# Fillers ahead of the projections, a first share of four heads scattered early, row modulations inside the row-max ramp, FFN weights loaded by GpSimd: an adaLN transformer block on 8 cores

## The chip, the cores and the metric

One Trainium2 chip, all 8 cores. Each core works alone on half of the queries of one of 4 batches (both halves compute the first attention for all 512 tokens of their batch, so no core waits for another). The metric is the device time of one execution in microseconds (us), that of the slowest core. Two versions are compared by runs on the same chip.

## The reference, cut to what matters

```python
mod = (silu(c) @ wmod).reshape(B, 6, 1, C)          # sa, ca, ga, sb, cb, gb; B = 4, C = 256
ga, gb = sign * max(abs, 0.25)
h = layernorm(x) * (1 + ca) + sa                     # x is (4, 512, 256) f32
x = x + ga * attention16(h, W_attn, W_proj)          # causal, 16 heads of 16 channels
h = layernorm(x) * (1 + cb) + sb
x = x + gb * ffn(h)    # RMS norm, a second causal 16-head attention that only modulates
                       # a low-rank term of the gate, silu gate * up, 1024 wide, down, residual
```

## The kernel before

**Order of the work.** The stages are: layernorm statistics of x, the column modulations sa and ca (16 matmuls of one column, L1025), 8 transposes of the normalized x (L1033), the query and key projections (24 matmuls, L902), the values (24 matmuls, L913), the row modulations ga, gb, sb, cb (`row_modulations`, 8 matmul records, L1014), the first attention, projection and norms, the second projections, the second attention with the FFN's matmuls in between, and the down projection. Every engine runs its own list of instructions in the order written, and waits on semaphores by hand-written counts.

**Precision by parts.** Weights and activations are split in a high and a low part (ScalarE rounds, VectorE or GpSimd subtracts). Queries and keys come out of the projection banks `QK1` (four, f = 0 to 3: queries and keys of heads 0 to 7, then of heads 8 to 15), and are cut in three bf16 parts: ScalarE the high part (L575), VectorE the rest, the middle and the low part (`split`, L722, L725, L727). `scatter` (L388 to L394) then moves these parts by DMA, from 128 partitions to the 96-row layout of `qp` and `kp` in which a head is one matmul: 12 DMAs of 128 KB for each 8 heads, 24 in all. SyncE (SP) issues those of high parts and of the queries' middle part (8 for each 8 heads), GpSimd (POOL) the others (4 for each 8 heads).

**The first attention.** Eight groups of two heads. For a group PE computes the scores once for the row maxima (5 steps, L931), VectorE reduces each (`row_max`, L735), PE turns the 8 columns of maxima (L938), VectorE writes them as two rows (`max_rows`, L745 and L747), and SP sends the rows to partitions 96 and 97 of `qp` (`maxima`, L413): the second computation of the scores (`scores_for_probs`, L966 and L969) subtracts the maximum in the same matmul. ScalarE exponentiates (L594), PE multiplies by the values (L985), VectorE divides (`quotients`). `items` is the list of 48 row-max steps and turns; the three banks `MAX` let PE run up to three items ahead of VectorE. `before[n]` is the number of items that PE does ahead of probability step n; ahead of step 0 it is the turn of group 0 and seven more ("the ramp"), each followed by one filler matmul (`keep_warm`, bf16, 128x512). At n >= 3 step n waits for exponential n - 2.

**Fillers.** 19 of them stand ahead of the column modulations.

**SP's queue.** x, c, wcols, wqk1, wv1, masks, ones, wrows, wproj, wqk2, wv2, win (1 MB), then the scatters of the first attention, three small loads, `maxima` 0, wup (1 MB), `maxima` 1, `b_raw`, `maxima` 2, wdown (1 MB), `maxima` 3 to 7.

**ScalarE.** Rounds wqk1, then wv1 (L602), then writes h (L609), high parts, values, and copies the row modulations to `mod_row` (L614 to L617) ahead of the first seven pieces of the second stage's weights (L631): wqk2 (2), wv2 (1), win (4). Only then come the exponentials, with the four wup pieces behind steps 4, 6, 8 and 10 and the four of wdown (L645) behind steps 32 to 38.

**GpSimd**, behind its scatters: the gates on `mod_row` (L504 to L512), `wproj`'s scaling (L516), `a_laid` (L521, waits for the three small loads), the low parts of all second-stage weights (L531, L539), the scaling of wdown (L546) and its low parts (L551).

## Time and profile before

| what | value |
|---|---|
| time, median of 3 runs (lowest, highest) | 161.83 us (160.35, 162.56) |
| the profiled execution's own time | 159.74 us |
| its span on the slowest core (core 7) | 157.9 us |
| spans of the 8 cores | 153.2 to 157.9 us |
| PE, DVE, ACT, POOL busy on core 7 | 86%, 63%, 46%, 39% |

The span runs from a core's first to its last instruction; the own time has 1.84 us more. PE is TensorE, PEld its weight loads, DVE VectorE, ACT ScalarE, POOL GpSimd, SPq the DMA issues of SyncE. L902 is line 902 of the kernel before. Matmuls are pipelined, so a modelled duration of one is longer than its distance to the next. All times below are us from the first instruction of the core.

### The profile page before, as it was taken

Reading aid. Unit: us, or ns where it says so; the run is one execution under the profiler, and the core shown is the slowest. Engines: PE = TensorE matmul, PEld = TensorE weight load, DVE = VectorE, ACT = ScalarE, POOL = GpSimd, SP = SyncE. Lnnn points to the kernel's source line nnn. Section 1 sums busy time; section 2 is a strip of 40 time slices with the busy share of each in tenths; the row PEclk is TensorE's granted clock in tenths of the full one; section 3 lists DMA queues with packets and bytes.
Section 4 is the critical chain, followed back from the end, with each engine's and each line's share of the span. In section 5 each row is a group of like instructions: output and inputs, shape, how many; then the busy total and the mean of one; then the engine's idle time right before and its main releaser. Section 6 shows DMA issues by size and latency. Waiting matters only on the chain.

```text
span 157.9 us, 2960 instructions; the slowest of 8 cores (153.2 to 157.9 us)
## 1 busy us (share of the span) xinstructions
PE 136.0 (86%) x1061; PEld 85.8 (54%) x1061; DVE 99.7 (63%) x332; ACT 73.4 (46%) x142; POOL 62.3 (39%) x75
## 2 busy tenths in 40 slices
PE   7874999688919978968989968998999999999792
PEld 2363796212505344433545715898877867663691
DVE  2456196299956489988404777690989564326661
ACT  3028234720626566545593086434124547544730
POOL 7034056999975351993075242159500000000000
PEclk9995599999985799999999999999999999999999
DMA  3999978990646200000000000179400000200001
GB/s 94 240 264 329 343 211 242 254 209 8 227 107 192 78 1 3 3 1 7 1 0 4 0 0 0 33 219 229 120 1 5 5 1 5 67 6 0 0 0 66
DMA packets 11697, 14.12 MB, mean 89 GB/s; under 512 B 2306, under 2 KB 9602, under 8 KB 11682
## 3 DMA queue, kind: packets, MB, share of 16 engines
q1 hardware_dynamic: 10946, 11.97, 27.0%
q0 software_dynamic: 736, 1.97, 4.6%
q8 instruction: 8, 0.13, 0.3%
q14 instruction: 7, 0.06, 0.1%
HBM read 7.82 MB, written 0.26 MB: 51 GB/s over the span
## 4 chain that ended last, share of the span: by engine, by line
PE 57%; DVE 16%; DMA 13%; ACT 5%; issue 4%; SPq 2%; POOL 1%; DVEq 0%; ACTq 0%
PE bank L902 16%; PE bank L985 10%; PE bank L966 8%; PE bank L931 7%; DVE bank L735 7%; DMA wv_whole<-in_wv_t 6%; DMA kp<-probs 4%; PE bank L1195 4%; DMA qp<-mrow 4%; PE bank L969 3%; PE bank L913 2%; PE bank L1154 2%; ACT probs L594 1%; PE bank L1057 1%; DVE ot L755 1%
## 5 line engine op out<-in xcount | busy, mean ns | idle before, releaser
L594 ACT ACTIVATE probs<-bank 128x512 f32<-128x512 f32 x60 | 34.1, 601 | 27.7 <-PE bank L969 27.4
L735 DVE CUSTOM_DVE_ANT_0 bank<-bank,past_all 128x384 f32<-128x384 f32 (+2 forms) x64 | 29.5, 513 | 10.4 <-PE bank L931 10.2
L920 PE MATMUL bank<-ones_bf 128*128 128x512 bf16 x71 | 22.0, 417 | 4.0 <-DVE mcol L735 2.1
L966 PE MATMUL bank<-qp,kp 98*128 98x384 bf16 (+2 forms) x64 | 17.6, 319 | 3.6 <-DMA qp<-mrow 3.0
L931 PE MATMUL bank<-kp,qp 96*128 96x384 bf16 (+2 forms) x64 | 16.5, 320 | 4.9 <-DVE mcol L735 3.2
L969 PE MATMUL bank<-future,ident_bf 128*128 128x128 bf16 (+1 forms) x128 | 20.1, 211 | 0.0
L735 DVE CUSTOM_DVE_ANT_0 bank<-bank,past_own 128x512 f32<-128x512 f32 (+3 forms) x32 | 14.7, 519 | 7.5 <-PE bank L931 7.5
L985 PE MATMUL bank<-probs,vaug 128*32 128x256 f32 (+5 forms) x256 | 17.6, 387 | 0.0
L902 PE MATMUL bank<-h_t,wqk 128*128 128x512 f32 (+1 forms) x48 | 12.5, 426 | 2.1 <-ACT h_t L609 2.0
L931 PEld LDWEIGHTS bank<-kp,qp 96*128 96x128 bf16 x64 | 5.0, 101 | 16.8 <-DVE mcol L735 9.9
L969 PEld LDWEIGHTS bank<-future,ident_bf 128*128 128x128 bf16 x128 | 12.7, 101 | 2.1 <-issue 0.9
L755 DVE STREAM_TRANSPOSE ot<-bank 128x512 f32<-128x512 f32 (+1 forms) x8 | 4.6, 579 | 14.4 <-PE bank L985 14.4
L920 PEld LDWEIGHTS bank<-ones_bf 128*128 128x128 bf16 x71 | 7.2, 105 | 11.8 <-issue 3.0
L735 DVE DVE_READ_ACCUMULATOR2_ANT mcol<- 128x1 f32 x96 | 13.0, 135 | 0.0
L902 PEld LDWEIGHTS bank<-h_t,wqk 128*128 128x128 f32 x48 | 9.8, 227 | 4.7 <-DVE wv L813 2.2
L966 PEld LDWEIGHTS bank<-qp,kp 98*128 98x128 bf16 x64 | 6.6, 103 | 8.9 <-DMA qp<-mrow 3.3
L985 PEld LDWEIGHTS bank<-probs,vaug 128*32 128x32 f32 x256 | 6.3, 110 | 6.8 <-issue 3.5
L966 PE MATMUL bank<-qp_own,kp 98*128 98x256 bf16 (+3 forms) x64 | 8.8, 235 | 0.0
L551 POOL TENSOR_TENSOR wdown_lo<-wdown,wdown_hi 128x512 fp32r<-128x512 f32 x4 | 5.1, 1272 | 7.5 <-ACT wdown_hi L645 7.5
L722 DVE TENSOR_TENSOR probs<-bank,probs 128x512 f32<-128x512 f32 (+1 forms) x8 | 4.9, 617 | 4.7 <-ACT probs L575 4.7
L575 ACT CAST probs<-bank 128x512 bf16<-128x512 f32 (+1 forms) x8 | 4.3, 533 | 7.4 <-PE bank L902 7.2
L966 PEld LDWEIGHTS bank<-qp_own,kp 98*128 98x128 bf16 x64 | 6.0, 98 | 2.8 <-issue 2.1
(142 smaller groups left out, 252.3 us busy)
## 6 DMA issues: line engine op xcount, KB each, us to landing
kp<-probs SPq DMA_DIRECT2D x12, 128.0 KB, 4.2
kp<-probs POOLq DMA_DIRECT2D x12, 128.0 KB, 3.9
qp<-probs SPq DMA_DIRECT2D x10, 128.0 KB, 4.2
wqk_whole<-in_wqk_t SPq DMA_DIRECT2D x2, 512.0 KB, 9.4
wrow_sb<-in_wrows SPq DMA_DIRECT2D x1, 1024.0 KB, 11.8
win_whole<-in_win_t SPq DMA_DIRECT2D x1, 1024.0 KB, 12.2
wup_whole<-in_wup_t SPq DMA_DIRECT2D x1, 1024.0 KB, 8.0
wdown<-in_wdown_t SPq DMA_DIRECT2D x1, 1024.0 KB, 6.5
```

The costliest lines, as they stand in the source:

```text
L551: pool.tensor_tensor(wdown_lo[:, at, :], wdown[:, at, :], f32(wdown_hi[:, at, :]), ALU.subtract).then_inc(wdown_ready, 1)
L594: act.activation(probs[:, n % RING, :], bank[2 + n % 3][:, :], ACT.Exp, scale=SCALE).then_inc(A.exp_done, 1)
L722: dve.tensor_tensor(rest(f)[:, 0:width], banks[f][:, 0:width], part(f, 0)[:, 0:width], ALU.subtract).then_inc(A.rest_ready, 1)
L735: ins = dve.tensor_tensor_reduce(seen, seen, past[:, T - width:T], 1.0, NEG, ALU.add, ALU.max, mcol[:, g % 2, place:place + 1])
L755: dve.transpose(o.rearrange("p b c -> p (b c)"), PV[u % 2][:, 0:A.queries]).then_inc(A.pv_read, 1)
L902: mm = pe.matmul(to, w[:, w_part, k, cols], src(x_part, k), start=((x_part, w_part, k) == (0, 0, 0)), stop=(last and n_part == len(parts) ...
L920: pe.matmul(to[:, :], ones_bf[:, :], ones_bf[:, :].unsqueeze(1).to_broadcast([P, T // P, P]), start=True, stop=True)
L931: mm = pe.matmul(MAX[i % 3][row:row + rows, at:at + width], queries(A)[0:KROWS, h, q:q + rows], kp[0:KROWS, h, 0:width], start=True, stop= ...
L966: pe.matmul(to[:, at:at + A.queries - q], kp[0:KROWS + MROWS, h, kb * P:(kb + 1) * P], queries(A)[0:KROWS + MROWS, h, q:A.queries], start= ...
L969: mm = pe.matmul(to[:, at:at + A.per_tile], ident_bf[:, :], future[:, 0:A.per_tile], start=False, stop=True)
L985: mm = pe.matmul(PV[u % 2][row:row + 2 * HD, q:A.queries], vaug[:, kb, h, :], probs[:, n % RING, at:at + A.queries - q], start=(kb == 0), ...
L1195: mm = pe.matmul(DOWN[q][:, 0:C], act_part[:, f, q * P:(q + 1) * P], w[:, f, :], start=(first_use and f == 0 and w is wdown_hi), stop=last)
```

## The change

- `FRONT_WARM = (26, 4, 8)`: 26 fillers ahead of the column modulations in place of 19, 4 behind them, 8 behind the transposes.
- The row modulations leave their place behind the values. They go, one (half, k) at a time, behind row-max items 1, 3, 5 and 7 of the ramp, into banks 2 and 3 (`ROWS`). The ramp's fillers come only after item 7. ScalarE copies them to `mod_row` behind three weight pieces; probability steps 0 and 1 wait for that, since they write the same banks.
- The rows of the first attention's first query and key weights are reordered so that heads 0 to 3 and 4 to 7 lie on alternate partitions. Scatters now come in shares: heads 0 to 3 and heads 4 to 7 (12 DMAs of 64 KB each), heads 8 to 15 (12 of 128 KB). Of the first share SP issues high parts alone and GpSimd the rest (6 and 6). SP issues the last three of share 2 behind `maxima` 0.
- win, wup and wdown are issued by GpSimd, behind its scatters. The three small loads are issued behind `maxima` 1.
- ScalarE rounds wv1 behind h instead of ahead of it, and VectorE takes wv1's low part behind h's.

The diff, its lines of context left out:

```diff
@@ -40,19 +40,19 @@
-EARLY_PIECES, PIECE_START = 7, 4
+SOON_PIECES, EARLY_PIECES, PIECE_START = 3, 7, 4
...
-WARM_ITEMS, NORM_WARM = (42, 46), (2, 4)
+FRONT_WARM, ROW_ITEMS, WARM_ITEMS, NORM_WARM = (26, 4, 8), (1, 3, 5, 7), (42, 46), (2, 4)
...
-SCATTERS = sum(n < 2 for n in Q_PART) + K_PART.count(0)
-SOFT_SCATTERS = 2 * TERMS - SCATTERS
+HARD, SOFT = ((0, 0), (0, 1), (1, 0)), ((0, 2), (1, 1), (1, 2))
+HARD_SOON, SOFT_SOON = ((0, 0), (1, 0)), ((0, 1), (0, 2), (1, 1), (1, 2))
...
@@ -133,8 +133,14 @@
-        self.scattered = [sem(f"{name}_scattered{c}") for c in range(KC)]
-        self.soft_scattered = [sem(f"{name}_soft_scattered{c}") for c in range(KC)]
+        count = lambda plan: 16 * sum((Q_PART, K_PART)[which].count(n) for which, n in plan)
+        self.shares = [(0, 0, UH), (0, 1, UH), (1, 0, HC)] if self.whole else [(0, 0, HC), (1, 0, HC)]
+        self.share_of = (0, 1, 2, 2) if self.whole else (0, 0, 1, 1)
+        self.plans = [(HARD_SOON, SOFT_SOON) if self.whole and n == 0 else (HARD, SOFT) for n in range(len(self.shares))]
+        self.scattered = [sem(f"{name}_scattered{n}") for n in range(len(self.shares))]
+        self.soft_scattered = [sem(f"{name}_soft_scattered{n}") for n in range(len(self.shares))]
+        self.hard_count = [count(hard) for hard, _ in self.plans]
+        self.soft_count = [count(soft) for _, soft in self.plans]
...
@@ -288,7 +294,7 @@
-        QK1, V1 = bank[2:6], bank[6:8]
+        QK1, V1, ROWS = bank[2:6], bank[6:8], bank[2:4]
...
@@ -385,24 +391,25 @@
-        def scatter(eng, A, f, n):
-            dst, parts, width = ((queries(A), Q_PART, A.queries), (kp, K_PART, T))[f % 2]
+        def scatter(eng, A, share, which, n):
+            chunk, first_row, heads = A.shares[share]
+            dst, parts, width = ((queries(A), Q_PART, A.queries), (kp, K_PART, T))[which]
+            landed = (A.scattered, A.soft_scattered)[eng is nc.gpsimd][share]
+            at = chunk * HC + first_row * heads
...
-                    eng.dma_start(dst[t:KROWS:TERMS, f // 2 * HC:(f // 2 + 1) * HC, 0:width],
-                                  part(f, n)[:, 0:width]).then_inc((A.scattered, A.soft_scattered)[eng is nc.gpsimd][f // 2], 16)
+                    eng.dma_start(dst[t:KROWS:TERMS, at:at + heads, 0:width],
+                                  part(2 * chunk + which, n)[first_row:P:HC // heads, 0:width]).then_inc(landed, 16)
...
-            def scatters(A):
-                for f in (0, 2):
-                    for g, n in ((f, 0), (f, 1), (f + 1, 0)):
-                        sp.wait_ge((A.hi_ready, A.mid_ready)[n], g + 1)
-                        scatter(sp, A, g, n)
+            def scatters(A, share, which, n):
+                sp.wait_ge((A.hi_ready, A.mid_ready)[n], 2 * A.shares[share][0] + which + 1)
+                scatter(sp, A, share, which, n)
...
@@ -430,23 +437,28 @@
-            sp.dma_start(win_whole[:, :, :], by_rows(win_t)).then_inc(win_landed, 16)
-            scatters(first)
+            for which, n in HARD_SOON:
+                scatters(first, 0, which, n)
+            for which, n in HARD:
+                scatters(first, 1, which, n)
+            for which, n in HARD[0:2]:
+                scatters(first, 2, which, n)
+            maxima(first, 0)
+            scatters(first, 2, *HARD[2])
+            maxima(first, 1)
...
-            maxima(first, 0)
-            sp.dma_start(wup_whole[:, :, :], by_rows(wup_t)).then_inc(wup_landed, 16)
-            maxima(first, 1)
...
-            sp.dma_start(wdown[:, :, :], by_rows(wdown_t)).then_inc(wdown_landed, 16)
...
-            scatters(second)
+            for share in range(KC):
+                for which, n in HARD:
+                    scatters(second, share, which, n)
...
@@ -482,10 +494,10 @@
-                for f in (0, 2):
-                    for g, n in ((f, 2), (f + 1, 1), (f + 1, 2)):
-                        pool.wait_ge((A.mid_ready, A.lo_ready)[n - 1], g + 1)
-                        scatter(pool, A, g, n)
+                for share, (chunk, _, _) in enumerate(A.shares):
+                    for which, n in A.plans[share][1]:
+                        pool.wait_ge((A.mid_ready, A.lo_ready)[n - 1], 2 * chunk + which + 1)
+                        scatter(pool, A, share, which, n)
...
@@ -497,6 +509,8 @@
+            for dst, src, landed in ((win_whole, win_t, win_landed), (wup_whole, wup_t, wup_landed), (wdown, wdown_t, wdown_landed)):
+                pool.dma_start(dst[:, :, :], src.rearrange("(k p) n -> p k n", p=P)).then_inc(landed, 16)
...
@@ -585,9 +599,9 @@
-                        for c in range(KC):
-                            act.wait_ge(A.scattered[c], 16 * SCATTERS)
-                            act.wait_ge(A.soft_scattered[c], 16 * SOFT_SCATTERS)
+                        for share in range(len(A.shares)):
+                            act.wait_ge(A.scattered[share], A.hard_count[share])
+                            act.wait_ge(A.soft_scattered[share], A.soft_count[share])
...
@@ -598,8 +612,6 @@
-            act.wait_ge(wv1_landed, 16)
-            act.copy(wv1[:, 0, :, :], wv1_whole[:, :, :]).then_inc(w1_hi_ready, 1)
...
@@ -608,14 +620,10 @@
+            act.wait_ge(wv1_landed, 16)
+            act.copy(wv1[:, 0, :, :], wv1_whole[:, :, :]).then_inc(w1_hi_ready, 1)
...
-            act.wait_ge(rows_full, 1)
-            act.copy(mod_row[:, 0:2 * C], MAX[0][:, :]).then_inc(rows_read, 1)
-            act.wait_ge(rows_full, 2)
-            act.copy(mod_row[:, SB], MAX[1][:, 0:C])
-            act.activation(mod_row[:, CB], MAX[1][:, C:2 * C], ACT.Identity, bias=1.0).then_inc(rows_read, 1)
...
@@ -630,7 +638,15 @@
-            for n in range(EARLY_PIECES):
+            for n in range(SOON_PIECES):
+                round_piece(n)
+            act.wait_ge(rows_full, 1)
+            act.copy(mod_row[:, 0:2 * C], ROWS[0][:, :]).then_inc(rows_read, 1)
+            act.wait_ge(rows_full, 2)
+            act.copy(mod_row[:, SB], ROWS[1][:, 0:C])
+            act.activation(mod_row[:, CB], ROWS[1][:, C:2 * C], ACT.Identity, bias=1.0).then_inc(rows_read, 1)
+            for n in range(SOON_PIECES, EARLY_PIECES):
...
@@ -808,13 +824,14 @@
-            for n, (w, whole) in enumerate(((wqk1, wqk1_whole), (wv1, wv1_whole))):
-                dve.wait_ge(w1_hi_ready, n + 1)
-                dve.tensor_tensor(w[:, 1, :, :], whole[:, :, :], f32(w[:, 0, :, :]), ALU.subtract).then_inc(w1_ready, 1)
+            dve.wait_ge(w1_hi_ready, 1)
+            dve.tensor_tensor(wqk1[:, 1, :, :], wqk1_whole[:, :, :], f32(wqk1[:, 0, :, :]), ALU.subtract).then_inc(w1_ready, 1)
...
+            dve.wait_ge(w1_hi_ready, 2)
+            dve.tensor_tensor(wv1[:, 1, :, :], wv1_whole[:, :, :], f32(wv1[:, 0, :, :]), ALU.subtract).then_inc(w1_ready, 1)
...
@@ -922,10 +939,11 @@
-                if heads[0] % HC == 0 or m == 0:
-                    pe.wait_ge(A.scattered[heads[0] // HC], 16 * SCATTERS)
-                    pe.wait_ge(A.soft_scattered[heads[0] // HC], 16 * SOFT_SCATTERS)
+                if heads[0] % UH == 0:
+                    share = A.share_of[heads[0] // UH]
+                    pe.wait_ge(A.scattered[share], A.hard_count[share])
+                    pe.wait_ge(A.soft_scattered[share], A.soft_count[share])
...
@@ -942,7 +960,7 @@
-                        pe.wait_ge(rows_read, i + 1)
+                        pe.wait_ge(sa_ca_ready, 1)
...
@@ -957,6 +975,9 @@
+                if n < 2 and A.whole:
+                    pe.wait_ge(rows_read, n + 1)
...
@@ -1003,21 +1024,27 @@
-            def row_modulations(half):
+            def row_modulation(half, k):
...
-                if half == 0:
-                    pe.wait_ge(sa_ca_ready, 1)
-                for k in range(KC):
-                    mm = pe.matmul(MAX[half][:, :], c_rep[:, k, :], wrow_sb[:, k, half * T:(half + 1) * T], start=(k == 0),
-                                   stop=(k == KC - 1))
-                mm.then_inc(rows_full, 1)
+                pe.wait_ge(first.hi_ready, half + 1)
+                pe.wait_ge(first.rest_ready, half + 1)
+                mm = pe.matmul(ROWS[half][:, :], c_rep[:, k, :], wrow_sb[:, k, half * T:(half + 1) * T], start=(k == 0),
+                               stop=(k == KC - 1))
+                if k == KC - 1:
+                    mm.then_inc(rows_full, 1)
+            def ramp_rows(i):
+                if i in ROW_ITEMS:
+                    row_modulation(*divmod(ROW_ITEMS.index(i), KC))
+                elif i > ROW_ITEMS[-1]:
+                    keep_warm(PV[1], 1)
...
-            keep_warm(bank[2], 19)
+            keep_warm(bank[2], FRONT_WARM[0])
...
@@ -1025,6 +1052,7 @@
+            keep_warm(bank[2], FRONT_WARM[1])
...
@@ -1032,7 +1060,7 @@
+            keep_warm(bank[2], FRONT_WARM[2])
...
@@ -1046,8 +1074,6 @@
-            row_modulations(0)
-            row_modulations(1)
...
@@ -1070,7 +1096,7 @@
-            attention(first, lambda i: keep_warm(PV[1], 1), while_landing)
+            attention(first, ramp_rows, while_landing)
...
@@ -1221,9 +1247,13 @@
-    def query_key(wq, wk):
+    def query_key(wq, wk, first_shares):
...
+        if first_shares == 2:
+            for w in (q, k):
+                w[0] = w[0].reshape(HD, 2, UH, C).transpose(0, 2, 1, 3).reshape(P, C)
...
@@ -1248,9 +1278,9 @@
-        "wqk1_t": query_key(w_attn[0:C], w_attn[C:2 * C]), "wv1_t": by_input(w_attn[2 * C:3 * C]),
+        "wqk1_t": query_key(w_attn[0:C], w_attn[C:2 * C], 2), "wv1_t": by_input(w_attn[2 * C:3 * C]),
...
-        "wqk2_t": query_key(L0_ffn_Wq, L0_ffn_Wk), "wv2_t": by_input(L0_ffn_Wv),
+        "wqk2_t": query_key(L0_ffn_Wq, L0_ffn_Wk, 1), "wv2_t": by_input(L0_ffn_Wv),
...
```

## Rows read from the trace of the kernel before

**Rows 1.** Spans and mean granted clock of the cores.
```profile
core 0: 156.2 us, clock 0.956
...
core 6: 153.2 us, clock 0.967
core 7: 157.9 us, clock 0.957
```

**Rows 2.** Core 7 by microsecond: window, length, PE, PEld, DVE, ACT, POOL busy (instructions), granted clock, DMA share, GB/s.
```profile
12.00:13.00 1.00, 0.02 (x1) 0.00 (x0) 1.00 (x2) 1.00 (x2) 0.57 (x1) 0.67 1.02 342
...
19.00:20.00 1.00, 1.00 (x6) 0.82 (x5) 0.69 (x2) 0.81 (x2) 0.00 (x0) 0.92 0.68 280
...
46.00:47.00 1.00, 0.00 (x0) 0.00 (x0) 0.00 (x0) 0.62 (x1) 0.14 (x1) 0.73 0.19 33
```

**Rows 3.** Timeline of PE, core 7: start, length, line, what, count [idle before <-releaser].
```profile
0.99 6.49 PE L920 MATMUL bank<-ones_bf 128*128 128x512 bf16 x19 [0.99 <-POOL ones_bf L464]
7.99 1.95 PE L1025 MATMUL bank<-c_silu,wcol_sb 128*128 128x1 f32 x16 [0.52 <-DMA wcol_sb<-in_wcols]
10.71 1.31 PE L1033 MATMUL bank<-ident,xh 128*128 128x128 f32 x8 [0.77 <-DVE xh L806]
14.01 8.11 PE L902 MATMUL bank<-h_t,wqk 128*128 128x512 f32 x24 [1.99 <-ACT h_t L609]
...
24.83 3.59 PE L1014 MATMUL bank<-wrow_sb,c_rep 128*128 128x512 f32 x8
29.94 0.38 PE L931 MATMUL bank<-kp,qp 96*128 96x512 bf16 x1 [1.52 <-DMA kp<-probs]
```

**Rows 4.** The chain that ended last, core 7: start, length, what.
```profile
23.75 5.96 DMA kp<-probs
...
41.44 5.55 DMA qp<-mrow
```

**Rows 5.** Timeline of DVE, core 7, the splits.
```profile
19.27 0.69 DVE L722 TENSOR_TENSOR probs<-bank,probs 128x512 f32<-128x512 f32 x1 [3.27 <-ACT probs L575]
...
25.82 0.69 DVE L727 TENSOR_TENSOR probs<-probs 128x512 bf16<-128x512 f32 x1
```

**Rows 6.** Timeline of the DMA issues of SP and POOL, core 7.
```profile
19.27 3.15 SPq L393 DMA_DIRECT2D qp<-probs  x5
...
22.52 1.59 POOL L393 DMA_DIRECT2D kp<-probs  x3 [0.19 <-issue]
...
40.77 1.30 SPq L413 DMA_DIRECT2D qp<-mrow  x2
```

**Rows 7.** DMA issues by name: count, KB each, median us from issue to landing.
```profile
win_whole<-in_win_t SPq DMA_DIRECT2D x1, 1024.0 KB, 12.2
...
qp_own<-probs POOLq DMA_DIRECT2D x2, 64.0 KB, 2.8
```

**Rows 8.** The first, second and last of eight row writes (DVE L745), core 7.
```profile
36.09 0.27 DVE L745 TENSOR_SCALAR mrow<-bank 8x128 bf16<-8x128 f32 x1
40.16 0.27 DVE L745 TENSOR_SCALAR mrow<-bank 8x128 bf16<-8x128 f32 x1
...
75.56 0.28 DVE L745 TENSOR_SCALAR mrow<-bank 8x128 bf16<-8x128 f32 x1 [1.14 <-PE bank L938]
```

**Rows 9.** The first and the last of them, core 6.
```profile
35.54 0.28 DVE L745 TENSOR_SCALAR mrow<-bank 8x128 bf16<-8x128 f32 x1
...
70.57 0.28 DVE L745 TENSOR_SCALAR mrow<-bank 8x128 bf16<-8x128 f32 x1 [1.14 <-PE bank L938]
```

**Rows 10.** Timeline of ACT, core 7: weight pieces of win, then the first exponentials.
```profile
30.55 2.18 ACT L631 CAST win<-win_whole 128x512 fp32r<-128x512 f32 x4
40.58 2.36 ACT L594 ACTIVATE probs<-bank 128x512 f32<-128x512 f32 x4 [7.84 <-PE bank L969]
```

**Rows 11.** Timeline of POOL, core 7: its wait for ACT late in the attention.
```profile
79.48 1.27 POOL L551 TENSOR_TENSOR wdown_lo<-wdown,wdown_hi 128x512 fp32r<-128x512 f32 x1 [6.85 <-ACT wdown_hi L645]
```

**Rows 12.** The column modulations in the timeline of PE, core 0.
```profile
9.96 2.72 PE L1025 MATMUL bank<-c_silu,wcol_sb 128*128 128x1 f32 x16 [3.17 <-DMA wcol_sb<-in_wcols]
```

## The prediction, made before the change was run

> **What bounds the kernel now.** I read the list of cores first. The slowest of this execution, core 7, spans 157.9 us, but core 6 does the same work in 153.2 and core 0 in 156.2 [rows 1]. The time is the worst of eight, so a saving on core 7 alone gives at most what the next core leaves.
>
> Then the chain of waits and the timelines up to the first attention. The clock by windows of 1 us shows two falls of TensorE from 2.4 to 1.2 GHz on core 7, at 12.3 us and at 46.5 us, the first over at about 19.2 [rows 2]. Ahead of the first PE did 19 fillers until 7.48, the column modulations until 9.94, transposes until 12.0, and nothing until 14.01, when the 24 query and key matmuls began; they took 8.11 us [rows 3]. Behind them VectorE splits until 26.51 [rows 5], while the DMAs carry the scatters; the first row-max matmul waits for a `kp` scatter that took 5.96 us to land [rows 4] and runs at 29.94 [rows 3]. From there VectorE is the limit: 4.07 us for a group [rows 8]. On core 7 there is a second wait, for the rows of group 1, 5.55 us [rows 4]; they were issued at 40.77 behind wup on the same queue [rows 6]. PE stood still, the clock fell at 46.5 [rows 2]. Its price is read from another core: from first to last row write core 7 needs 39.47 us [rows 8], core 6, which has no such wait, 35.03 [rows 9]. So the wait and the slow clock behind it cost 4.4 us, on core 7 alone.
>
> **The first fall of the clock.** 19 fillers took 6.49 us [rows 3]; one has 512 columns, 0.213 us at 2.4 GHz and 0.427 at 1.2. Seven more at 2.4 GHz end at 0.99 + 6.49 + 7 x 0.213 = 8.97. The column modulations wait 1.0 us for them, 8.97 to 10.9, which costs nothing since VectorE is busy with the normalized x until 11.5. Then 4 fillers until 11.8, the transposes (some 1.1 us when all their data is there) until 12.9, where they ended at 12.0. ScalarE wrote h from 12.42, because wv1's rounding stood ahead; that is now behind. So h starts at 12.95, 0.5 us later, and is rounded at 14.4; the 8 fillers end at 14.55. Projections start at 14.55 in place of 14.01.
>
> If the clock stays up, 8 matmuls take 1.7 us; then h's low part is due (ScalarE's second pair of 1.45 us ends at 15.8, VectorE's 0.7 behind it at 16.5). The first bank is full at 16.9, the second at 17.4, the last at 17.4 + 12 x 0.213 = 19.95, where it was 22.1. VectorE's four splits take 26.51 - 19.27 = 7.24 us [rows 5]. The first began at 19.27 and now begins at 17.55; the fourth ends at 24.8. Gain so far 1.7 us.
>
> **The scatters.** Heads 0 to 3 need only the first two splits (until 21.2). SP issues 6 for them, 17.6 to 21.3 at the 0.62 us of one (3.15 us for five, [rows 6]). GpSimd issues 6 at 0.53 us (1.59 for three, [rows 6]), the last after the low part of keys, at 21.3 to 22.3. A 64 KB scatter landed in 2.8 us on a quiet queue [rows 7], the critical 128 KB one in 5.96 [rows 4]. I take 3.5, nearer to the first: half the bytes, and win's megabyte no longer stands ahead. First row-max at 25.3, with bounds 24.9 (VectorE's own splits) and 28.3, against 29.94. Gain at this point 4.6 us, at least 1.6.
>
> The extra 12 issues are on SP (22 x 0.62 = 13.6 us, minus what a full queue took before) and on POOL (14 for 8, +3.2 us). SP has share 1 out at 26.3 and five of share 2 at 29.4. Group 2 needs share 1 at 25.3 + 8.1 = 33.4, group 4 needs share 2 at 25.3 + 16.3 = 41.6; its last three go out behind `maxima` 0 (25.3 + 6.2 = 31.5), at about 35. All hidden, by 4 us or more. If that cover were gone, VectorE would wait a microsecond for each.
>
> **Row modulations.** They took 3.59 us of PE in a stretch where PE waited for a DMA anyway, 1.52 us of idle behind them [rows 3], so their removal gives nothing by itself; it only allows the earlier start. In the ramp one call is two records, 0.9 us. Two items with one call are 0.22 + 0.22 + 0.9 = 1.34 us, and VectorE needs 4.07 x 2/5.5 = 1.5 for two items. Cost nothing at 2.4 GHz, 4 x 1.2 = 4.6 us less what the three banks buffer at 1.2 GHz. POOL's gates, projection weight and low parts start 3 to 6 us later in relation to the attention. POOL waited 6.85 us for ScalarE late in the attention [rows 11]: hidden.
>
> **FFN weights on GpSimd.** Issued behind its last scatter, at 26.7. The issue of 256 long pieces isn't in the trace; bounds are 0.53 us (the price of a scatter of 128 pieces) and, for wdown with 1024, 8 x 0.53 = 4.2; I take 1, 1 and 2.5. Probability step 0 is due at 25.3 + 10 = 35.3 (29.94 to 40.0 before), and ScalarE must round win's four pieces first, 2.18 us [rows 10], which before were done 7.84 us ahead [rows 10]. So win must land at 33.1. It took 12.2 us in a full queue [rows 7]; 1.05 MB at the 280 to 342 GB/s of [rows 2] is 3.1 to 3.7 us, plus 2.5 that a 64 KB one takes beyond its bytes [rows 7]; from 27.7, with the scatters of share 2 alongside, that is 33 to 35. I charge 0.5 us, with bounds 0 and 5.8 (12.2 us again: landing at 38.9).
>
> The row DMAs now have no megabyte ahead of them on their queue, but three beside it. A rule of the Trainium skill bears on this. DMA: Bandwidth & Descriptors, SWDGE vs HWDGE vs iDMA, says that each DMA engine takes turns between the queue fed by GpSimd and those fed by hardware. By that rule the wait of group 1 is gone on every core: core 7 would give 4.4 us. The same section says that GpSimd writes its descriptors into SBUF and that VectorE's two-port modes lock it out. By that rule the scatters beside the splits would suffer; no run here shows such a lock, three DMAs in 1.59 us beside VectorE's splits speak against it.
>
> **The sum.** A core like 7: start -4.6, wait of group 1 -4.4, win +0.5, busier DMAs under the first two rows +0.3: -8.2. Core 6: -3.8, to 149.4. The late core: on core 0 the column weights landed at 9.96 [rows 12], its 26 fillers end at about 8.3, so a gap is left in which the clock may fall as before; with it the fillers behind are paid at 0.43 us each and the projections end no earlier than before, and only the share of four heads gives, about 2 to 2.5 us. Between that and 4.6 I take 3 for it, and 1 for its own short wait for rows: 156.2 - 4 = 152.2. The slowest core is then 152.2 and not 7; with 1.84 around it 154.0, or 5.7 under the profiled 159.74. The median of the runs, 161.83, is 2.1 above the profiled one; part of that excess is the row wait on unlucky cores, which goes too. I forecast 154.8.
>
> **Rivals.** (a) The clock falls at the front on most cores all the same. For: all eight fell before, and on late cores a stretch of one-column matmuls without fillers is left. Against: the stretch without dense work shrinks from 6.5 us (7.5 to 14.0) to 1.9 on core 7. Gain 2.3 at the start and about 1 of the wait: 161.83 - 3.3 = 158.5; with one core of eight only it is inside my forecast. (b) The clock falls in the new gap between the values (22.9) and the first row-max (25.3). For: 2.4 us of idle is what preceded the fall at 46.5. Against: 1.5 us before did no harm. Price: row modulations at half speed, 2 to 3 us: 157.5. (c) The other side: win on GpSimd's queue. If it lands at 38.9, exponential 0 ends 6 us late, PE stops at step 3, VectorE three items later; the clock falls too (the 3 us more that such a fall cost on core 7, of its 4.4). 154.8 - 0.5 + 5.8 + 3 = 163.1, slower than before by 1.3. It decides at a landing 7.5 - 3 = 4.5 us behind the 33.1 wanted, at 37.6. Against it: win was the last of eleven loads then, and is the first of its queue now. (d) The splits, not the DMAs, were the limit, and the DMAs are bound by their 3 MB of scatters: start at 28.3, gain 1.6 in place of 4.6: 157.8.
>
> **Numbers.** Forecast 0.58, (a) 0.14, (b) 0.12, (c) 0.05, (d) 0.11. About 2% (3.2 us) is what can be told from no change; the bounds are 158.6 and 165.1. The forecast gives faster nearly always; (a) and (d) give it in half and two thirds of the cases, (b) in two thirds. Faster 0.86, within 2% 0.10, slower 0.04. Range 150.5 (all cores like 6, less 1 us) to 158.7.
>
> **What would show it.** Granted clock 1.00 from 12 to 20 us; L902 in some 5.5 us; first row-max at 25 to 26; no clock fall near 46 us; first to last L745 in 35 us on every core; win landing ahead of 34 and ScalarE's first exponential within 10.5 us of the first row-max. I am wrong if 12 to 20 us shows 0.50 on most cores, if the ramp takes over 11 us, or if exponential 0 waits for win.

## The result: 167.31 us, slower by 4.3%

| | before | after |
|---|---|---|
| time, median (lowest, highest; runs) | 160.58 us (158.87, 162.8; 10) | 167.31 us (165.65, 169.23; 8) |
| ratio to before, 95% interval | | 1.0434 [1.0361, 1.0508] |
| profiled execution, its slowest core | 159.74 us, 157.9 us | 167.28 us, 165.5 us |

Medians, here and below, are of all executions, some of them in a second, slower state in which part of the chip shows a lower clock; the ratios compare only executions outside it, and a run without a ratio has fewer than three of those and gives no verdict.

Predicted were 154.8 us and a range of 150.5 to 158.7; the sign is wrong. The cores after, to set beside [rows 1]:

```profile
core 0: 158.7 us, clock 0.957
...
core 2: 165.5 us, clock 0.928
...
core 4: 165.1 us, clock 0.928
core 5: 157.8 us, clock 0.957
```

Each of the eight is slower than the same core before, by 2.1 to 11.6 us, and the spread is wide. I read core 2, the slowest. TensorE's timeline (start, duration; in brackets the idle time before and what ended it):

```profile
0.99 8.72 PE L937 MATMUL bank<-ones_bf 128*128 128x512 bf16 x26 [0.99 <-POOL ones_bf L476]
...
14.84 5.99 PE L919 MATMUL bank<-h_t,wqk 128*128 128x512 f32 x24
...
24.83 0.59 PE L949 MATMUL bank<-kp,qp 96*128 96x512 bf16 x2 [1.13 <-DMA kp<-probs]
...
35.05 0.38 PE L937 MATMUL bank<-ones_bf 128*128 128x512 bf16 x1
45.11 0.58 PE L987 MATMUL bank<-qp,kp 98*128 98x512 bf16 x1 [9.68 <-DMA qp<-mrow]
```

The front is as forecast: the 24 projections take 5.99 us and not 8.11 [rows 3], the first row-max matmul runs at 24.83, on the other cores at 24.3 to 26.0, and not at 29.94 [rows 3, 4]. Five microseconds are won. Then TensorE stands still for 9.68 us, before the first probability score, and waits for the rows of maxima of group 0. All eight cores have that wait, of 8.5 to 10.0 us. The same core by windows:

```profile
core 2: us, PE busy (x) PEld busy (x) DVE busy (x) ACT busy (x) POOL busy (x), PEclk, DMA share, GB/s
...
28.00:32.00 4.00, 3.94 (x16) 1.41 (x15) 3.96 (x19) 0.92 (x3) 3.92 (x4) 1.00 0.71 181
32.00:36.00 4.00, 2.40 (x12) 1.01 (x12) 3.88 (x19) 0.00 (x0) 3.83 (x3) 1.00 1.01 335
36.00:40.00 4.00, 0.00 (x0) 0.00 (x0) 0.75 (x4) 2.18 (x4) 2.65 (x3) 0.71 1.03 351
40.00:44.00 4.00, 0.00 (x0) 0.00 (x0) 0.00 (x0) 0.00 (x0) 0.00 (x0) 0.50 1.10 270
44.00:48.00 4.00, 2.89 (x12) 1.45 (x12) 1.63 (x6) 0.00 (x0) 0.00 (x0) 0.50 0.86 145
48.00:52.00 4.00, 3.49 (x18) 2.19 (x18) 2.70 (x11) 3.44 (x7) 2.83 (x5) 0.50 0.03 10
```

From 40 to 44 us no engine does anything; the DMA engines are full (the share rounds above 1) and the clock falls to 1.2 GHz behind TensorE's last matmul of 35 us. What is on the queues: SP's issues,

```profile
27.62 5.20 SPq L402 DMA_DIRECT2D qp<-probs  x5
32.87 1.41 SPq L420 DMA_DIRECT2D qp<-mrow  x2
34.33 2.06 SPq L402 DMA_DIRECT2D kp<-probs  x3
36.43 1.40 SPq L420 DMA_DIRECT2D qp<-mrow  x2
```

and GpSimd's:

```profile
27.24 0.74 POOL L513 DMA_DIRECT2D win_whole<-in_win_t  x1
27.96 0.73 POOL L513 DMA_DIRECT2D wup_whole<-in_wup_t  x1
28.67 0.92 POOL L513 DMA_DIRECT2D wdown<-in_wdown_t  x1
```

Three megabytes are put on GpSimd's queue within 2.4 us. The rows of group 0, 2 KB each, are issued at 32.87 and used at 45.11. How the DMA engines shared the time between 36 and 40 us (queue: packets, MB, share of 16 engines; q0 is GpSimd's, q1 is SP's):

```profile
q0 software_dynamic: 295, 1.13, 82.4%
q1 hardware_dynamic: 295, 0.27, 20.9%
...
kp<-probs SPq DMA_DIRECT2D x1, 128.0 KB, 12.0
```

As many packets from one queue as from the other, 295 and 295, and on no core do the two counts differ by more than 4 in this stretch; but GpSimd's have 1.13 MB / 295 = 3.8 KB and SP's 0.27 MB / 295 = 0.9 KB. SP's queue gets a fifth of the bytes, 0.27 / 4 = 0.0675 MB per us. Ahead of the rows it holds the five `qp` scatters of share 2, 5 x 128 KB = 0.64 MB, issued from 27.62 on. At 0.0675 MB per us these alone take some 9.5 us, an estimate of the size of the 12.2 us between the rows' issue and their use. ScalarE:

```profile
36.77 2.18 ACT L639 CAST win<-win_whole 128x512 fp32r<-128x512 f32 x4 [5.50 <-DMA win_whole<-in_win_t]
48.02 2.17 ACT L608 ACTIVATE probs<-bank 128x512 f32<-128x512 f32 x4 [9.08 <-PE bank L990]
```

win is there at 36.8, against 33.1 wanted, but that is not what the exponential waited for. It begins 2.9 us behind the score of 45.11. Before, on core 7, it began at 40.58 [rows 10], 0.55 us behind the score:

```profile
40.03 0.38 PE L966 MATMUL bank<-qp,kp 98*128 98x512 bf16 x1
```

What it waited for is the last `kp` scatter, issued behind the rows at some 35.8 and landed 12.0 us later, at 47.8; five of the other cores show that wait by its name. So two waits end within 3 us of each other here, TensorE's for the rows and ScalarE's for the last scatter. From first to last row write (to set beside [rows 8, 9]):

```profile
31.14 0.27 DVE L761 TENSOR_SCALAR mrow<-bank 8x128 bf16<-8x128 f32 x1
...
82.64 0.28 DVE L761 TENSOR_SCALAR mrow<-bank 8x128 bf16<-8x128 f32 x1 [2.55 <-PE bank L956]
```

51.5 us, where core 6 before took 35.03 [rows 9]: 16.5 more. The wait for the rows is 9.7 of that; the other 6.8 is the late exponential and the slow clock behind it (0.50 until 52 us), which this trace doesn't separate. On the eight cores first to last takes 44.0 to 51.5 us. Against core 7 before the start is 4.95 earlier, the last row 7.1 later [rows 8]; the span is 7.6 longer.

### The profile page after: what moved, and what is told of

The parts are those of the page before. It is cut to its first block, busy times and chain, and to the rows that moved or that the text cites. A ratio compares the mean times of both kernels' runs of the same rounds, so it can differ in the third digit from the quotient of the medians.

```text
span 165.5 us, 3015 instructions; the slowest of 8 cores (157.8 to 165.5 us)
## 1 busy us (share of the span) xinstructions
PE 139.0 (84%) x1072; PEld 87.8 (53%) x1072; DVE 102.1 (62%) x332; ACT 73.6 (44%) x142; POOL 66.7 (40%) x84
## 3 DMA queue, kind: packets, MB, share of 16 engines
q1 hardware_dynamic: 9330, 8.69, 19.9%
q0 software_dynamic: 1680, 5.24, 10.7%
## 4 chain that ended last, share of the span: by engine, by line
PE 62%; DVE 17%; DMA 7%; issue 5%; ACT 4%; SPq 1%; POOL 1%; DVEq 0%; ACTq 0%; POOLq 0%
PE bank L919 12%; PE bank L1006 10%; PE bank L987 9%; PE bank L949 8%; DMA kp<-probs 7%; PE bank L937 7%; DVE bank L751 6%; PE bank L1221 4%; PE bank L990 3%; PE bank L930 2%; PE bank L1180 2%; DVE probs L738 2%; DVE probs L743 1%; ACT probs L608 1%; DVE probs L741 1%
## 5 line engine op out<-in xcount | busy, mean ns | idle before, releaser
L987 PE MATMUL bank<-qp,kp 98*128 98x384 bf16 (+2 forms) x64 | 20.4, 363 | 10.7 <-DMA qp<-mrow 9.7
L937 PE MATMUL bank<-ones_bf 128*128 128x512 bf16 x82 | 24.0, 422 | 3.6 <-DVE mcol L751 1.7
L949 PE MATMUL bank<-kp,qp 96*128 96x384 bf16 (+2 forms) x64 | 17.8, 349 | 5.8 <-DVE mcol L751 4.6
L990 PE MATMUL bank<-future,ident_bf 128*128 128x128 bf16 (+1 forms) x128 | 21.7, 223 | 0.0
L937 PEld LDWEIGHTS bank<-ones_bf 128*128 128x128 bf16 x82 | 8.5, 107 | 13.9 <-issue 4.2
L949 PEld LDWEIGHTS bank<-kp,qp 96*128 96x128 bf16 x64 | 5.9, 110 | 15.3 <-DVE mcol L751 9.8
L919 PE MATMUL bank<-h_t,wqk 128*128 128x512 f32 (+1 forms) x48 | 10.4, 370 | 0.2 <-ACT h_t L680 0.2
L919 PEld LDWEIGHTS bank<-h_t,wqk 128*128 128x128 f32 x48 | 8.0, 188 | 2.7 <-issue 1.1
L402 POOL DMA_DIRECT2D kp<-probs x15 | 7.9, 530 | 1.1 <-DVE probs L741 1.0
L949 PE MATMUL bank<-kp,qp_own 96*64 96x512 bf16 (+3 forms) x64 | 6.6, 308 | 0.8 <-issue 0.8
```

The costliest lines, as they stand in the source:

```text
L402: eng.dma_start(dst[t:KROWS:TERMS, at:at + heads, 0:width], part(2 * chunk + which, n)[first_row:P:HC // heads, 0:width]).then_inc(landed, 16)
L919: mm = pe.matmul(to, w[:, w_part, k, cols], src(x_part, k), start=((x_part, w_part, k) == (0, 0, 0)), stop=(last and n_part == len(parts) ...
L937: pe.matmul(to[:, :], ones_bf[:, :], ones_bf[:, :].unsqueeze(1).to_broadcast([P, T // P, P]), start=True, stop=True)
L949: mm = pe.matmul(MAX[i % 3][row:row + rows, at:at + width], queries(A)[0:KROWS, h, q:q + rows], kp[0:KROWS, h, 0:width], start=True, stop= ...
L987: pe.matmul(to[:, at:at + A.queries - q], kp[0:KROWS + MROWS, h, kb * P:(kb + 1) * P], queries(A)[0:KROWS + MROWS, h, q:A.queries], start= ...
L990: mm = pe.matmul(to[:, at:at + A.per_tile], ident_bf[:, :], future[:, 0:A.per_tile], start=False, stop=True)
```

## The experiments

The queue theory: the loss is the FFN weights on a queue of their own, whose packets take turns with SP's backlog. The first rival (the expectations call it E): the last three scatters of share 2 went behind `maxima` 0, while exponential 0 waits for all of them (L603 and L604 of the change: the bf16 parts share `probs`' memory). The second: too many bytes, whatever the order. A later one, G in the expectations, is that win ahead of the scatters sets when the row maxima start. "Before" was 160.75, 161.16, 160.18 and 159.92 us in the four sessions.

### Weights on one queue or the other, alone

**e1_ffn_on_sp**, the change with the weights back on SP:

```diff
+            sp.dma_start(win_whole[:, :, :], by_rows(win_t)).then_inc(win_landed, 16)
             for which, n in HARD_SOON:
...
             maxima(first, 0)
+            sp.dma_start(wup_whole[:, :, :], by_rows(wup_t)).then_inc(wup_landed, 16)
             scatters(first, 2, *HARD[2])
...
             maxima(first, 2)
+            sp.dma_start(wdown[:, :, :], by_rows(wdown_t)).then_inc(wdown_landed, 16)
...
-            for dst, src, landed in ((win_whole, win_t, win_landed), (wup_whole, wup_t, wup_landed), (wdown, wdown_t, wdown_landed)):
-                pool.dma_start(dst[:, :, :], src.rearrange("(k p) n -> p k n", p=P)).then_inc(landed, 16)
```

> The changed kernel with win, wup and wdown back on SP's queue in the places of the kernel before (win ahead of the scatters, wup behind the rows of group 0, wdown behind those of group 2). Theory A (the megabytes on GpSimd's queue starve SP's queue, packet for packet, and everything else in the change is a gain): the rows of group 0 land 3 to 5 us after their issue, the first probability step comes 10 to 11 us after the first row-max in place of 20, and the time is 153 to 157 us. Theory D (the early start is itself worth nothing, it only moves the wait): the first row-max is back at 28 to 30 us or a wait of 3 us or more stands behind it, and the time is 159 to 163 us.

**e2_only_pool**, the kernel before with SP's three loads removed and GpSimd's two lines (the last two of the diff) in their place, nothing else:

> The kernel before with one part of the change: win, wup and wdown issued by GpSimd behind its scatters, nothing else. Theory A: SP's last scatters and the rows of group 0 stand against the megabytes; the rows of group 0, issued near 37 us, land 6 us or more after their issue or the scatters ahead of them are late by as much, and the time is 164 to 169 us. If instead another part of the change (shares, row modulations in the ramp, fillers) is what loses, the time is within 2 us of the kernel before, 159 to 162 us.

Measured: e1 168.12 us, 1.0462 [1.041, 1.0514]; e2 167.29 us, 1.0382 [1.0312, 1.0452]. e2 shows that the weights on GpSimd alone cost about all that the change cost. On its core 2 the score waits as in the change, at a first row-max of 28.98:

```profile
47.17 0.61 PE L964 MATMUL bank<-qp,kp 98*128 98x512 bf16 x1 [7.95 <-DMA qp<-mrow]
```

All its cores have that wait, of 7.4 to 8.9 us. SP's queue suffers most when GpSimd's loads set in: from 32 to 34 us core 2 has 154 of GpSimd's packets and 8 of SP's, though three scatters issued from 28.96 to 32.52 were still under way; from 36 to 40 the counts are 276 and 270. What makes the first two microseconds worse isn't shown.

But e1, without the weights on GpSimd, is no faster. There the rows come in time, and ScalarE waits for something else (core 6; then TensorE's wait for ScalarE):

```profile
34.15 2.17 ACT L640 CAST win<-win_whole 128x512 fp32r<-128x512 f32 x4
46.01 2.17 ACT L609 ACTIVATE probs<-bank 128x512 f32<-128x512 f32 x4 [9.68 <-DMA kp<-probs]
46.75 0.48 PE L988 MATMUL bank<-qp,kp 98*128 98x384 bf16 x1 [6.75 <-ACT probs L609]
```

```profile
34.74 1.42 SPq L420 DMA_DIRECT2D qp<-mrow  x2
36.21 0.44 SPq L448 DMA_DIRECT2D wup_whole<-in_wup_t  x1
36.69 3.69 SPq L402 DMA_DIRECT2D kp<-probs  x3
```

The last three scatters are issued behind wup's megabyte, and exponential 0 waits for them. ScalarE's 9.68 us isn't the price, since it stands idle for 7.84 before too [rows 10]; TensorE's wait is, 6.75 us here and 4.1 to 6.5 on the other cores. Queue theory and first rival are both true, each hidden by the other.

### The last three scatters

**e5_last_three_ahead** is e1 with them ahead of `maxima` 0; **e11_after_last_three** is the change with the same edit, weights on GpSimd.

```diff
-            for which, n in HARD[0:2]:
+            for which, n in HARD:
                 scatters(first, 2, which, n)
             maxima(first, 0)
-            scatters(first, 2, *HARD[2])
```

> The kernel of e1_ffn_on_sp (all FFN weights on SP) with one move: SP issues the last three scatters of heads 8 to 15 ahead of the rows of group 0 and of wup, not behind them. Theory E (the first exponential waits for every scatter, since the parts lie in the memory of the probabilities; in e1 the last three stood behind wup and landed at 41 to 46 us): the first exponential is back at 10 to 11 us behind the first row-max, the PE wait of 4 to 7 us on ScalarE is gone, and the time falls by 6 to 10 us from e1's 168, to 155 to 161 us. If the cause of e1 is another one (the order of win, the ramp with its row modulations), the time stays above 164 us.

> The changed kernel with one move: the last three scatters of heads 8 to 15 ahead of the rows of group 0; the FFN weights stay on GpSimd's queue. Theory A and E: each of the two waits is enough by itself (rows of group 0 landed at 45.1, the last scatter at 47.8), so this undoes only the later one and adds to the queue ahead of the rows: 165 to 168 us. If the order of SP's queue alone were the cause, 159 to 162 us as e5.

| | last three behind rows 0 | ahead |
|---|---|---|
| weights on GpSimd | 167.31 (the change) | 169.12, 1.0588 [1.0517, 1.066] (e11) |
| weights on SP | 168.12 (e1) | 161.7, 1.0031 [0.9972, 1.0089] (e5) |

Either repair alone gives nothing or less, both together 5.6 us in the medians and 4.0% by the ratios (1.0434 to 1.0031). In e11 the backlog ahead of the rows is larger by 0.38 MB, and the wait for them on core 2 grows from 9.68 to 11.97 us, on the mean of the cores from 9.3 to 11.9. At 0.0675 MB per us it would have been 5.6 more, but GpSimd's loads are nearly through by 44 us, and SP's queue then has the engines for itself.

### Is it GpSimd, or any second queue?

**e3_short_pieces**: the change, each load cut into DMAs of 1 KB columns, so that packets should be short. **e4_act_queue**: the change, the three loads issued by ScalarE, behind the values.

```diff
-                pool.dma_start(dst[:, :, :], src.rearrange("(k p) n -> p k n", p=P)).then_inc(landed, 16)
+                for at in range(0, width, C):
+                    pool.dma_start(dst[:, :, at:at + C], src.rearrange("(k p) n -> p k n", p=P)[:, :, at:at + C]).then_inc(landed, 16)
```

> The changed kernel with the same bytes on GpSimd's queue, each load of win and wup cut in four column quarters, so that a contiguous piece is 1 KB in place of 4 KB; wdown has pieces of 1 KB already. Theory A in its packet form (the engines take one packet of each queue in turn, and the long one has most of the bytes): SP's queue gets about half of the bytes in place of a fifth, its backlog drains in half the time or less, and the rows of group 0 land 4 to 8 us after their issue in place of 12; 158 to 163 us. Theory B (what counts is the sum of the bytes in flight, however they are cut): the rows land 11 to 13 us after their issue, 166 to 168 us. GpSimd then issues 4 more microseconds.

> The changed kernel with win, wup and wdown issued by ScalarE behind the values, some 3 us earlier than GpSimd did, on a queue fed by hardware. Theory A (any second queue with long packets starves SP's): the rows of group 0 still land 8 us or more after their issue, 162 to 167 us. Theory C (it is GpSimd's software-made queue that has precedence or is special): the rows land in 3 to 5 us, 154 to 158 us.

e3 gave 169.21 us (two runs). Its packets hardly got shorter: on core 2, from 36 to 40 us, GpSimd's queue shows 281 with 0.91 MB, still 3.2 KB each, so it tells nothing of packet length. It did something else. The issue of win and of wup took GpSimd 2.9 us each in place of 0.7, the weights' bytes came later, and the wait for the rows fell to 3.8 to 6.8 us (mean 5.4), from 8.5 to 10.0 (mean 9.3). Yet exponential 0 began at 47.69 on core 2, against 48.02 in the change (mean of the cores 46.9 and 46.8), and waited for the last `kp` scatter. With rows that come sooner nothing is won while the last scatters come as late as before.

e4 gave 166.04 us (165.51 to 171.99, three runs). From 40 to 44 us on core 6:

```profile
q10 hardware_dynamic: 587, 0.60, 58.3%
q1 hardware_dynamic: 587, 0.54, 53.6%
```

Again packet for packet, here with packets of 1.0 KB beside 0.9, and SP's share is one half. But this is the last of the three megabytes, wdown, whose rows in memory are 1 KB long. win and wup, with rows of 4 KB, came before it in packets of 4.1 KB; from 28 to 32 us on the same core:

```profile
q10 hardware_dynamic: 187, 0.77, 63.8%
q1 hardware_dynamic: 40, 0.03, 2.3%
```

That start is worse than turns again. From 34 to 37 us three queues with work have 110, 110 and 109 packets, and SP's 0.09 MB to 0.45 of ScalarE's. In that time TensorE waited, 7.63 us on core 6, for a `kp` scatter that a row-max step needs; exponential 0 began at 48.68, as late as in the change. So a second queue with a backlog starves the first whether GpSimd or ScalarE feeds it; that long packets make it worse is read from the shares, no run has varied them alone.

### The fillers alone

**e7_fillers_only**, the kernel before with 26, 4 and 8 fillers:

```diff
-            keep_warm(bank[2], 19)
+            keep_warm(bank[2], 26)
...
+            keep_warm(bank[2], 4)
...
+            keep_warm(bank[2], 8)
```

> The kernel before with the fillers alone: 26 ahead of the column modulations, 4 behind them, 8 behind the transposes. Theory F (the clock stays up and that alone moves the projections' end 2 us forward, but the scatters wait for the DMAs): granted clock 1.00 from 12 to 20 us, L902 in 6 us in place of 8.1, first row-max 1 to 2 us earlier, 158.5 to 160 us. Rival (the fillers' gain is taken back by a later start or by the scatters' landing): within 0.5 us of the kernel before. Rival (a part of the slowdown is the fillers'): above 161 us.

163.71 us (162.38 to 164.58, four runs): no gain, and too few runs to call it slower. L902 takes 6.0 us on every core, as forecast, and the first row-max comes at 29.7 to 35.4, on the mean at 32.8, where the kernel before has 30.1. Core 1:

```profile
20.00:24.00 4.00, 4.00 (x26) 3.19 (x25) 3.83 (x8) 1.52 (x3) 2.38 (x6) 1.00 1.02 222
24.00:28.00 4.00, 2.02 (x5) 0.57 (x3) 0.41 (x1) 2.52 (x6) 3.89 (x5) 1.00 1.07 217
28.00:32.00 4.00, 0.00 (x0) 0.00 (x0) 0.00 (x0) 2.33 (x5) 3.83 (x3) 0.51 1.07 221
```

The DMA engines are full from 16 us on, and scatters issued earlier landed no earlier, but later; why later isn't shown. TensorE is done earlier, idles longer and its clock falls to 1.2 GHz.

### Where the weights may stand on SP's queue

e5 still waits: the first row-max is at 25.7 to 28.5 us, since win stands ahead of the scatters. Four orders were tried on top of it.

**e6_wup_behind_rows1**: wup behind `maxima` 1, its pieces from step 8 on.

```diff
             maxima(first, 0)
-            sp.dma_start(wup_whole[:, :, :], by_rows(wup_t)).then_inc(wup_landed, 16)
             maxima(first, 1)
+            sp.dma_start(wup_whole[:, :, :], by_rows(wup_t)).then_inc(wup_landed, 16)
```

> The kernel of e5 with wup issued behind the rows of group 1 and not ahead of them, and ScalarE's pieces of wup from step 8 on and not from step 4. Theory A and E together: no row wait of the kind that cost core 7 of the kernel before 4.4 us, on any core; the probability steps follow the ramp without a PE wait above 1 us until step 8; 153 to 157 us, 1 to 3 us under e5. If wup beside the rows of group 0 did no harm in e5, the two agree within 1 us.

**e8_pool_late**: e6 with wup and wdown issued by GpSimd, but only behind wproj's scaling, at some 43 us.

```diff
+            for dst, src, landed in ((wup_whole, wup_t, wup_landed), (wdown, wdown_t, wdown_landed)):
+                pool.dma_start(dst[:, :, :], src.rearrange("(k p) n -> p k n", p=P)).then_inc(landed, 16)
```

> As e6, but wup and wdown are issued by GpSimd behind the scaling of the projection weights, some 12 us later than in the changed kernel, when SP's queue holds nothing but the rows. Theory A in the form that the harm is done to a backlog (the rows wait for their own queue's scatters, which get one packet for each long packet of GpSimd's): with no backlog the rows of groups 1 and 2 land in 3 to 4.5 us beside 2 MB of weights; 153 to 158 us, within 1.5 us of e6. If megabytes beside the rows hurt them even so, they land in 6 us or more and the time is 160 us or more.

**e9_quarters**: wup and wdown in quarters of 256 KB, behind `maxima` 0 to 4. **e10_win_behind_rows**: win too, the twelve quarters two by two behind `maxima` 0 to 5, and no piece of win rounded ahead of step 4:

```diff
             maxima(first, 0)
+            sp.dma_start(win_whole[:, 0, 0 * T:1 * T], by_rows(win_t)[:, 0, 0 * T:1 * T]).then_inc(win_landed, 16)
+            sp.dma_start(win_whole[:, 0, 1 * T:2 * T], by_rows(win_t)[:, 0, 1 * T:2 * T]).then_inc(win_landed, 16)
             maxima(first, 1)
...
```

> The kernel of e5 (FFN weights on SP, every scatter ahead of the rows) with wup and wdown cut in four loads of 256 KB each, which SP issues two behind the rows of group 0 and two behind those of group 1 (wup), one, one and two behind those of groups 2, 3 and 4 (wdown). If rows are late because a whole megabyte (and the small loads) stands ahead of them on their own queue, the PE waits of 1 to 2 us for rows that e5 shows are under 0.5 us each and the time is 157 to 160 us. If the waits come from the landing itself, it equals e5 within 1 us, 161 to 162 us.

> As e9, and win too is taken out from ahead of the scatters: it goes in quarters behind the rows of groups 0 and 1, wup behind 2 and 3, wdown behind 4 and 5, and ScalarE rounds win's and wup's pieces between exponentials 4 to 14. Theory G (the DMA engines are busy without a break from 16 to 35 us, so what stands ahead of the scatters decides when the attention begins): first row-max at 24.4 to 26 us on every core, as in the changed kernel, where e5 has 25.2 to 28.5; no fall of the clock in the ramp; 154 to 157 us. If the start was not the limit, the time equals e9's.

e6: 166.41 us (162.62 to 167.64, five runs, no verdict). wup's megabyte, the three small loads and `b_raw` are now issued together, from 43.69 us on core 7, and stand ahead of group 2's rows: a wait of 4.76 us there at 54.68, of 2.5 to 4.1 on the other cores, where e5 has none over 1.7. e8: 169.92 us, 1.0577 [1.0456, 1.0699], the worst: on core 4

```profile
57.68 0.61 PE L987 MATMUL bank<-qp,kp 98*128 98x512 bf16 x1 [8.31 <-DMA qp<-mrow]
```

and SP's three small loads and `b_raw`, which seemed harmless, are the backlog this time (KB each, median us from issue to landing; 4.7 and 3.2 us on e10's core 0):

```profile
wo_sb<-in_wo SPq DMA_DIRECT2D x1, 256.0 KB, 13.3
b_raw<-in_b_mat SPq DMA_DIRECT2D x4, 64.0 KB, 9.7
```

e9: 162.38 us (159.33 to 165.69, four runs), not told from e5: the row waits are gone (0.9 us at most), ScalarE waits 1.5 to 2.6 us for wup. e10: 160.11 us, 1.0015 [0.9963, 1.0066]. Its first row-max is at 24.1 to 26.2 on all cores, 25.1 on the mean for e5's 26.8, so with the fillers win's place costs some 1.7 us of start. What is left is ScalarE, which waits 2.0 to 2.7 us for win and 3.4 to 5.0 for wup (core 0):

```profile
49.76 0.62 ACT L651 CAST wup<-wup_whole 128x512 fp32r<-128x512 f32 x1 [4.58 <-DMA wup_whole<-in_wup_t]
```

### The fillers again, and the two kernels that repair the change

**e12_e5_no_fillers** is e5 with `FRONT_WARM = (19, 0, 0)`. **e13_late_pieces** is e10 with `b_raw` behind wup, wup rounded from step 12 on and no extra fillers; **e14_late_pieces_fillers** has the change's fillers.

```diff
-SOON_PIECES, EARLY_PIECES, PIECE_STEPS = 3, 3, (4, 5, 7, 8, 10, 11, 13, 14, 16, 18, 20)
+SOON_PIECES, EARLY_PIECES, PIECE_STEPS = 3, 3, (4, 5, 7, 8, 12, 14, 15, 17, 19, 21, 23)
...
+            sp.wait_ge(zeroed, 2)
+            for g in range(4):
+                sp.dma_start(b_raw[g * BLK:g * BLK + R, :], b_mat).then_inc(b_landed, 16)
             maxima(first, 5)
```

> The kernel of e5 with the fillers of the kernel before (19, none, none). Theory F and G: the projections end 2 us later but the scatters wait for the DMA engines anyway; the first row-max comes within 1 us of e5's, PE has less idle time ahead of it, and the time is 160 to 162 us, equal to e5's. If the fillers do give time once the order of the queues is mended, it is 2 us or more above e5, 163 to 165 us.

> The kernel of e10_win_behind_rows (all FFN weights on SP's queue in quarters, each behind a group's rows, the last three scatters ahead of the first rows) with no filler more than before, b_raw behind wup, and the pieces of wup rounded from probability step 12 on in place of 10. The theory (the start comes from the four-head scatters, the fillers give nothing, and e10 lost what ScalarE waited for wup, 3.4 to 5.0 us, of which TensorE saw some 2.8) expects the first row-max at 24.5 to 26.5 us, no wait of ScalarE for wup over 1 us, and 156 to 158 us, ratio 0.97 to 0.985. The rival, that without the fillers the clock falls between values and first row-max, or that the late pieces only move the wait to GpSimd and to the FFN's first matmuls, expects 160 or more.

> e13 with the change's fillers, 26, 4 and 8. The theory, by e5 against e12 (161.7 against 159.8), expects 0 to 2 us more than e13: 157 to 160 us. The rival (e10 had the earliest starts of all, 24.1 to 26.2 us, because of its fillers, once the queue no longer stood in the way) expects less than e13 by 1 us or more.

| | us | ratio to before | first row-max, mean of 8 cores |
|---|---|---|---|
| e5, fillers, win ahead of the scatters | 161.7 | 1.0031 [0.9972, 1.0089] | 26.8 |
| e12, the same without | 159.78 | 0.9909 [0.9822, 0.9995] | 26.1 |
| e13, weights behind the rows, without | 158.53 | 0.9802 [0.9717, 0.9888] | 26.0 |
| e14, the same with fillers | 156.34 | 0.9725 [0.9657, 0.9793] | 24.6 |

e14 is the fastest; e13 by itself isn't clear of 2%, and ScalarE still waits there up to 3.5 us for wup, where 1 was expected. Where DMAs bound the start (e5 and e12), fillers gave none of it; with win out of the way they are worth 26.0 - 24.6 = 1.4 us of start. Without fillers, in turn, win's place is worth nothing (26.1 and 26.0). These are one execution each, whose cores lie 2 to 3 us apart. By the ratios e14 is 0.8% or 1.2 us faster than e13, less than the 2.2 of the medians, and the intervals overlap; the expectation for e14 (0 to 2 us worse than e13) failed. The cores of e14; then, of its core 6, TensorE's timeline at the start, and the first and the last row of maxima:

```profile
core 0: 150.7 us, clock 0.977
...
core 6: 150.0 us, clock 0.998
core 7: 154.9 us, clock 0.967
```

```profile
14.38 5.99 PE L930 MATMUL bank<-h_t,wqk 128*128 128x512 f32 x24
...
24.52 0.59 PE L960 MATMUL bank<-kp,qp 96*128 96x512 bf16 x2 [1.28 <-DMA kp<-probs]
```

```profile
30.67 0.27 DVE L772 TENSOR_SCALAR mrow<-bank 8x128 bf16<-8x128 f32 x1
...
66.14 0.28 DVE L772 TENSOR_SCALAR mrow<-bank 8x128 bf16<-8x128 f32 x1 [1.14 <-PE bank L967]
```

First to last row 35.5 us as in [rows 9], the start 4.9 us earlier, and the span 150.0 where core 6 had 153.2 [rows 1]. Its clock hardly falls at all (0.998). The other cores lose theirs at some time between 40 and 60 us, where ScalarE still waits 2.0 to 2.5 us for win and then 0.5 to 2.0 for wup. The page of e14 also ends the second rival (queue: packets, MB, share):

```profile
q1 hardware_dynamic: 11570, 11.84, 27.0%
q0 software_dynamic: 864, 2.10, 4.8%
```

11.84 + 2.10 = 13.9 MB, where the change moves 8.69 + 5.24 = 13.9: the bytes are the same, only their order and queue differ, and the time is 11 us less.

## Why the prediction was wrong

- **First fall of the clock, projections.** Right: granted 1.00 from 12 to 20 us on seven cores (0.80 on core 6), L919 in 5.99 us on core 2 where some 5.5 were wanted, 26 fillers end at 9.7 where I had 9.0.
- **The scatters.** Right in size, a 64 KB scatter landed in 2.1 to 2.8 us (I took 3.5), first row-max at 24.3 to 26.0 (25.3). The reason was half right: on the mean of the cores the kernel before has 30.1, the fillers alone (e7) 32.8, the shares and the rest of the change with win ahead and no fillers (e12) 26.1, and with win out of the way and fillers 24.6 (e14) and 24.8 (the change). So some 4.0 of the 5.3 us come without the fillers and without win's move, and the last 1.3 to 1.5 need both. Rival (d), that the DMAs bind, holds for e7 and e5.
- **"Its last three go out behind maxima 0 ... All hidden, by 4 us or more."** Wrong. I asked when groups 2 and 4 need them, not when exponential 0 does. It needs every scatter, and it is due 10 us behind the first row-max. Missed was a wait on another engine: in the change the last scatter lands at 47.8 and exponential 0 begins at 48.02, some 2.4 us later than the rows alone would have it; in e1 TensorE stands still for 4.1 to 6.8 us behind it, and e1 against e5 is 6.4 us of time.
- **Row modulations, POOL's delay, issue cost.** Right: the first row write is 6.3 us behind the first row-max (6.2 expected), a load of a megabyte costs GpSimd 0.73 to 0.92 us, and no engine waits longer than before (1.5 us) for what GpSimd makes later.
- **"The row DMAs now have no megabyte ahead of them on their queue, but three beside it ... busier DMAs +0.3."** This is the term that turned the sign: 0.3 charged, and the wait of all cores is 8.5 to 10.0 us; alone (e2) the weights on GpSimd cost 3.8%. I had the rows' queue empty but for themselves. The five scatters of share 2, which I had issued myself by 29.4, stood ahead of them, and I summed their issue times and not their bytes. The Trainium skill, DMA: Bandwidth & Descriptors, Queues, rings and completion order, says that a DMA engine goes round its queues by whole packets. The trace agrees once both queues have run for some microseconds (295 to 295, 587 to 587), and not at the start (154 to 8 in e2). I had used turns as a promise that a second queue delays the rows little; by packets it is so only with nothing ahead, and with equal packets.
- **The wait of group 1 "gone on every core".** It is gone as such and came back as the wait of group 0 on every core. In e14 waits for rows in the ramp are 0.3 us at most, so the 4.4 us can be had, but by order on one queue.
- **Rival (c)** had the right resource and the wrong victim. win landed at 36.8, within my bounds of 33 to 38.9 and 3.7 us late; the rows landed at 45.1 and win was not felt. Its condition (a landing after 37.6) was met on no core: they have 34.6 to 37.3. At 0.05 it had less than the side deserved: no rival asked what the new queue does to SP's.
- **Rivals (a) and (b).** No fall of the clock at the front or in the gap on core 2, and at the front on core 6 alone. (a) shows on single late cores of e14 (core 7, 10 to 16 us).

What the forecast claimed of fillers, shares, row modulations and the order of wv1 together is roughly borne out by e14: 156.34 us for 154.8, with the slowest core at 154.9 for 152.2; row modulations and wv1 were not run alone. Where and when the weights and the last three scatters went cost the other 11 us.

Left open: whether shorter packets on GpSimd's queue would have helped (e3 didn't make them), why SP's queue gets even less than its turn when the other sets in, why the scatters of e7 land later, and how much e14 really gains over e13.

## What to carry to other kernels

Before a transfer is moved to another queue, add up the bytes in flight on the old one ahead of each small, urgent DMA: a second queue takes its turns packet by packet, so a backlog of 0.64 MB that would drain in some 2 us at the 351 GB/s of the trace takes some 9 beside long packets (both estimates). With the last three scatters ahead, one queue instead of two was worth 5.6% (e11 against e5); with the weights in pieces behind each urgent DMA, and rounded later, e14 is 11 us faster than the change. And for each DMA that is put later, ask every engine that waits for it, by the counts it waits for, not by the data that it reads.
